# Remainder rows of an expert pair moved to partitions 0 and 64, and multiplied by two 64-row matmuls into two banks

### Which function is being tuned?

```python
def _L1_ffn_ref(x, gate_w, gate_b, w1, b1, w3, b3, w2, b2, sw1, sb1, sw3, sb3, sw2, sb2):
    xf = x.reshape(-1, D)                       # D = 128, H = 176, 8 experts
    scores = jax.nn.softmax(xf @ gate_w.T, axis=-1)
    _, idx = lax.top_k(scores + gate_b, K)      # K = 2
    w = jnp.take_along_axis(scores, idx, axis=-1)
    rw = jnp.zeros((T, E)).at[jnp.arange(T)[:, None], idx].add(w)
    h = jax.nn.silu((jnp.einsum('td,edh->teh', xf, w1) + b1) * (jnp.einsum('td,edh->teh', xf, w3) + b3))
    oe = jnp.einsum('teh,ehd->ted', h, w2) + b2
    y = jnp.einsum('te,ted->td', rw, oe)
    z = _expert(xf, sw1, sb1, sw3, sb3, sw2, sb2)
    return (y + z).reshape(shape)
```

### What was edited?

The order of the rows of a remainder chunk changes: 48 rows of the even expert and 16 of the shared one in partitions 0 to 63, 48 of the odd and 16 of the shared in 64 to 127. The second weights' remainder and its biases come by four DMAs, each with a range of rows, into a buffer `moved`. The columns of W1 and W3 for these chunks are copied by GpSimd, in five instructions, into the free buffer `pT`. In a join the remainder matmul of each half becomes two matmuls with 64 rows and 128 columns, one for each expert, on the upper and the lower rows of the array; they write two banks. The main matmuls and VectorE's additions are as before, but for the banks.

```diff
+MOVED_ROWS = ((0, 0, REM), (REM, 2 * REM, P // 2 - REM), (P // 2, REM, REM), (P // 2 + REM, P // 2 + REM, P // 2 - REM))
...
-            sp.dma_start(w[:, n0:], wpack[:, n0:]).then_inc(w_in1, 16)
+            sp.dma_start(w[:, n0:], wpack[:, n0:W_AT["W2rem"][0]]).then_inc(w_in1, 16)
+            for to, rows, n in MOVED_ROWS:
+                sp.dma_start(moved[to:to + n, :], wpack[rows:rows + n, b1_rest:]).then_inc(moved_in, 16)
...
         def late_bank(name, n):
-            return {"route": bank[3], "chunk": bank[(0, 3, 4, 5)[n % 4]], "turn_rw": bank[2], "join": bank[1 + n % 2]}[name]
+            return {"route": bank[3], "chunk": bank[(0, 3, 4, 5)[n % 4]], "turn_rw": bank[6]}[name]
+
+        def join_bank(n, odd):
+            return (bank[1], bank[2], bank[7], bank[6])[n % 2 * 2 + odd]
...
+                elif name == "sum3":
+                    pool.wait_ge(qk3_ready, 1)
+                    pool.wait_ge(w_in1, 16)
+                    pool.wait_ge(moved_in, 16 * len(MOVED_ROWS))
+                    for i, n3 in enumerate(("W1", "W3")):
+                        at, half = W_AT[n3][0] + NX * P, P // 2
+                        g.tensor_copy(view(pT, i * NR * P, [[P, NR], [half, 2], [1, REM]]), view(w, at, [[P, NR], [REM, 2], [1, REM]]))
+                        g.tensor_copy(view(pT, i * NR * P + REM, [[P, NR], [half, 2], [1, half - REM]]),
+                                      view(w, at + 2 * REM, [[P, NR], [half - REM, 2], [1, half - REM]]))
+                    g.tensor_scalar(moved_cols("b1", NX, NCH), moved_cols("b1", NX, NCH), 0.5, None, ALU.mult).then_inc(rest_ready, 1)
...
                         else:
                             e = 2 * n
-                            mm(o, chunk(hu[:, 3 * n + 2], c), wc("W2rem", e * E, (e + 2) * E), start=True, stop=False, skip_group_check=True)
                             for j in range(2):
-                                a = mm(o[:, j * E:(j + 1) * E], chunk(hu[:, 3 * n + j], c), wc("W2main", (e + j) * E, (e + j + 1) * E),
+                                rows = j * P // 2
+                                mm(join_bank(n, j)[:, c * E:(c + 1) * E], chunk(hu[rows:rows + P // 2, 3 * n + 2], c),
+                                   moved_cols("W2rem", (e + j) * E, (e + j + 1) * E, rows, rows + P // 2),
+                                   start=True, stop=False, skip_group_check=True, tile_position=(rows, 0))
+                            for j in range(2):
+                                a = mm(join_bank(n, j)[:, c * E:(c + 1) * E], chunk(hu[:, 3 * n + j], c), wc("W2main", (e + j) * E, (e + j + 1) * E),
                                        start=False, stop=True, skip_group_check=True)
```

More of the change, by code:

```diff
@@ L130 @@
           ("tk", TKN), ("WvT", E), ("WoT", E), ("query_mask", QI), ("sum_queries", MT), ("head_mask3", H1), ("earlier", NE * NE), ("half", P),
-          ("gamma1", 1), ("gamma2", 1), ("gamma3", 1), ("bdown", 1), ("b1", NCH), ("b3", NCH),
+          ("gamma1", 1), ("gamma2", 1), ("gamma3", 1), ("bdown", 1),
           ("fWq", E), ("fWdown", L), ("fWup", 2 * E), ("fWo", E), ("fWg", NE), ("fWe", NE * E),
           ("aWq", E), ("aWk", E), ("aWv", E), ("aWo", E), ("gateT", NE),
-          ("W1", NCH * P), ("W3", NCH * P), ("W2main", NX * E), ("W2rem", (NE + NSH) * E)]
+          ("W1", NCH * P), ("W3", NCH * P), ("W2main", NX * E), ("b1", NCH), ("b3", NCH), ("W2rem", (NE + NSH) * E)]
 R_COLS = [("bv", E), ("rv_first", D0), ("rv_last", D0), ("bo", E), ("fbq", E), ("fbkv", 2 * E), ("fbo", E),
@@ L167, in held_back, with moved_cols @@
             return signal, max(k, 0)
-        w = sb("w", P, W_N)
+        b1_rest = W_AT["b1"][0] + NX
+        w = sb("w", P, W_AT["W2rem"][0])
+        moved = sb("moved", P, W_N - b1_rest)
         r = sb("r", P, R_N)
+        def moved_cols(name, a, b, p0=0, p1=P):
+            at = W_AT[name][0] - b1_rest
+            return moved[p0:p1, at + a:at + b]
         def wc(name, a=0, b=None, p0=0, p1=P):
@@ L269, in build @@
         xo = sb("xo", P, C, E)
+        rest13 = pT[:].rearrange("p i c q -> p (i c q)")[:, 0:2 * NR * P].rearrange("p (w n) -> p w n", w=2)
         bank = [ctx.enter_context(nc.psum_tensor(f"bank{j}", [P, 512], F32)) for j in range(4)]
@@ L286, in build @@
         r_in, r_late_in, small_in = (sem(n) for n in ("r_in", "r_late_in", "small_in"))
+        moved_in, rest_ready = sem("moved_in"), sem("rest_ready")
         tv_in, pick_ready, tables_ready = sem("tv_in"), sem("pick_ready"), sem("tables_ready")
@@ L337, in late_bank, with hidden_bias @@
         def late_bank(name, n):
-            return {"route": bank[3], "chunk": bank[(0, 3, 4, 5)[n % 4]], "turn_rw": bank[2], "join": bank[1 + n % 2]}[name]
+            return {"route": bank[3], "chunk": bank[(0, 3, 4, 5)[n % 4]], "turn_rw": bank[6]}[name]
+        def join_bank(n, odd):
+            return (bank[1], bank[2], bank[7], bank[6])[n % 2 * 2 + odd]
         def late_before(name, n):
-            used = [p for p in LATE if p[0] in ("route", "turn_rw", "join") or p[0] == "chunk" and p[1] < NCH]
+            used = [p for p in LATE if p[0] == "route" or p[0] == "chunk" and p[1] < NCH]
             same = [p for p in used[:used.index((name, n))] if late_bank(*p) is late_bank(name, n)]
             return same[-1] if same else None
+        def hidden_bias(name, n):
+            q = IN_TURN[n]
+            return wc(name, q, q + 1) if q < NX else moved_cols(name, q, q + 1)
         def expert_place(by, p, c):
@@ L537, in rest @@
                         act.wait_ge(ab_ps, n + 1)
+                        if n == 2:
+                            act.wait_ge(rest_ready, 1)
                         act.wait_ge(*held_back(u_ready, n - 1))
                         act.activation(ha[:, n % 2], late_bank("chunk", n)[:, 0:S], idn, scale=0.5,
-                                       bias=wc("b1", IN_TURN[n], IN_TURN[n] + 1)).then_inc(a_ready, 1)
+                                       bias=hidden_bias("b1", n)).then_inc(a_ready, 1)
                     if 2 <= n < NCH and n % 2 == 0 or n == NCH:
@@ L993, in rest @@
                         dve.wait_ge(a_ready, n + 1)
-                        v.scalar_tensor_tensor(hu[:, n], late_bank("chunk", n)[:, S:2 * S], wc("b3", IN_TURN[n], IN_TURN[n] + 1), ha[:, n % 2],
+                        v.scalar_tensor_tensor(hu[:, n], late_bank("chunk", n)[:, S:2 * S], hidden_bias("b3", n), ha[:, n % 2],
                                                ALU.add, ALU.mult).then_inc(u_ready, 1)
@@ L1002, in rest @@
                 elif name == "join":
-                    src = late_bank("join", n)
                     dve.wait_ge(eo_ps, n + 1)
@@ L1011, in rest @@
                                     dve.wait_ge(eo_acc, (e - 1) * C + c + 1)
-                                v.scalar_tensor_tensor(xo[:, c], src[:, (c * 2 + e % 2) * E:(c * 2 + e % 2 + 1) * E], rw[:, c, e:e + 1],
+                                v.scalar_tensor_tensor(xo[:, c], join_bank(n, e % 2)[:, c * E:(c + 1) * E], rw[:, c, e:e + 1],
                                                        (xo if e else x3)[:, c], ALU.mult, ALU.add).then_inc(eo_acc, 1)
@@ L1016, in rest @@
                             dve.wait_ge(eo_acc, (NE - 1) * C + c + 1)
-                            v.tensor_tensor(xo[:, c], src[:, c * 2 * E:c * 2 * E + E], xo[:, c], ALU.add).then_inc(eo_acc, 1)
+                            v.tensor_tensor(xo[:, c], join_bank(n, 0)[:, c * E:(c + 1) * E], xo[:, c], ALU.add).then_inc(eo_acc, 1)
             turns("DVE", piece)
@@ L1328, in rest @@
                         bk, q = late_bank("chunk", n), IN_TURN[n]
-                        mm(bk[:, 0:S], wc("W1", q * P, q * P + P), xfT[:], start=True, stop=True)
-                        mm(bk[:, S:2 * S], wc("W3", q * P, q * P + P), xfT[:], start=True, stop=True).then_inc(ab_ps, 1)
+                        if n == 2:
+                            pe.wait_ge(rest_ready, 1)
+                        w1, w3 = (wc(i, q * P, q * P + P) if q < NX else rest13[:, i == "W3", (q - NX) * P:(q - NX + 1) * P] for i in ("W1", "W3"))
+                        mm(bk[:, 0:S], w1, xfT[:], start=True, stop=True)
+                        mm(bk[:, S:2 * S], w3, xfT[:], start=True, stop=True).then_inc(ab_ps, 1)
                 elif name == "turn_rw":
                     pe.wait_ge(rw_ready, 1)
-                    late_free("turn_rw", 0)
                     for c in range(C):
@@ L1337, in rest @@
                 elif name == "join":
-                    dst = late_bank("join", n)
-                    late_free("join", n)
+                    if n >= 2:
+                        pe.wait_ge(eo_acc, 2 * C * (n - 1))
                     if n == NP:
@@ L1345, in rest @@
                     for c in range(C):
-                        o = dst[:, c * 2 * E:(c + 1) * 2 * E]
                         if n == NP:
-                            mm(o[:, 0:E], chunk(rwT, c), b2s[:], start=True, stop=False)
```

(12 more changed lines are left out.)

### What did one profiled run look like?

How to read it: one execution, slowest core, us unless ns; L and a number is a source line. 1 busy time by engine, 2 the same in 40 slices (tenths; PEclk the granted TensorE clock), 3 DMA queues, 4 the chain that set the end, 5 groups by cost and what they waited for, 6 DMA issues and landing times.

```text
span 124.1 us, 2670 instructions; the slowest of 8 cores (122.1 to 124.1 us)
## 1 busy us (share of the span) xinstructions
PE 111.0 (89%) x1070; PEld 84.9 (68%) x1070; DVE 73.3 (59%) x191; ACT 50.3 (41%) x126; POOL 31.3 (25%) x57
## 2 busy tenths in 40 slices
PE   5999968999999999898999995889888799999991
PEld 2565746777767875586896882768445687789880
DVE  0530899464662817899996376741044288597861
ACT  4027079688887013111101461027911135853400
POOL 6209995000000000795771324300000200000000
PEclk9999999999999999999999999999999999999998
DMA  3356499980000000000000000000000000000001
GB/s 58 66 102 178 184 325 321 325 315 26 11 0 0 5 5 0 0 0 5 0 0 0 0 0 3 5 0 0 0 0 0 0 8 0 0 0 0 0 0 42
DMA packets 1486, 6.16 MB, mean 50 GB/s; under 512 B 185, under 2 KB 962, under 8 KB 1346
## 3 DMA queue, kind: packets, MB, share of 16 engines
q1 hardware_dynamic: 1250, 5.80, 15.5%
q10 hardware_dynamic: 224, 0.19, 0.7%
HBM read 5.86 MB, written 0.13 MB: 48 GB/s over the span
## 4 chain that ended last, share of the span: by engine, by line
PE 55%; issue 17%; DVE 16%; ACT 5%; DMA 2%; POOL 1%; POOLq 1%; DVEq 0%
PE bank L1379 6%; PE spread L1136 5%; PE bank L1115 5%; PE spread L1155 4%; PE bank L1225 3%; PE bank L1354 2%; PE bank L1356 2%; DMA xin<-x_in_dram 2%; PE bank L1329 2%; PE spread L1047 2%; PE bank L1330 2%; PE spread L1181 2%; ACT pm L478 2%; DVE nmx L753 2%; PE spread L1254 2%
## 5 line engine op out<-in xcount | busy, mean ns | idle before, releaser
L1379 PE MATMUL bank<-idle 128*128 128x256 f32 (+3 forms) x88 | 24.0, 407 | 3.6 <-POOL idle L558 1.3
L1379 PEld LDWEIGHTS bank<-idle 128*128 128x128 f32 x88 | 15.8, 208 | 11.6 <-issue 2.4
L753 DVE TENSOR_REDUCE nmx<-bank 128x2 f32<-128x512 f32 x16 | 10.3, 684 | 6.4 <-PE bank L1123 6.4
L478 ACT ACTIVATE pm<-bank,nmx 128x256 f32<-128x256 f32 x32 | 12.6, 487 | 3.3 <-DVE nmx L753 3.3
L1136 PE MATMUL spread<-w,pm 128*128 128x128 f32 x64 | 9.1, 280 | 1.5 <-ACT pm L478 1.4
L484 ACT ACTIVATE pT<-spread 128x512 f32<-128x512 f32 x16 | 8.9, 595 | 3.6 <-PE spread L1136 3.3
L1115 PE MATMUL bank<-kT,qbd 64*64 64x256 f32 x128 | 9.7, 388 | 0.0
L1136 PEld LDWEIGHTS spread<-w,pm 128*128 128x128 f32 x64 | 6.9, 141 | 2.6 <-ACT pm L478 2.2
L601 POOL TENSOR_TENSOR rs_b<-ve_b,expo 128x1 f32<-128x1 f32 x2 | 1.1, 570 | 29.7 <-DVE ve_b L799 29.1
L1123 PEld LDWEIGHTS bank<-tkw,qr 64*64 64x64 f32 x128 | 5.1, 133 | 1.9
L1155 PE MATMUL spread<-pT,tv 128*64 128x128 f32 x64 | 5.9, 286 | 0.2 <-DVE tv_left L693 0.2
(11 more groups left out here) (284 smaller groups left out, 236.8 us busy)
## 6 DMA issues: line engine op xcount, KB each, us to landing
w<-wpack_dram SPq DMA_DIRECT2D x1, 3944.0 KB, 17.1
tv<-rel_v_rows_dram SPq DMA_DIRECT2D x1, 736.0 KB, 7.1
r<-rpack_dram SPq DMA_DIRECT2D x1, 264.0 KB, 7.2
w<-wpack_dram SPq DMA_DIRECT2D x1, 263.0 KB, 3.2
r<-rpack_dram SPq DMA_DIRECT2D x1, 136.0 KB, 5.6
out_dram<-xo SPq DMA_DIRECT2D x2, 64.0 KB, 1.6
w<-wpack_dram SPq DMA_DIRECT2D x1, 125.0 KB, 3.6
w<-wpack_dram ACTq DMA_DIRECT2D x1, 125.0 KB, 4.7
```

The costliest lines, as they stand in the source:

```text
L478: a = act.activation(pm[:, s % 2, c, j], score_banks[s % 2][c][:, j * S:(j + 1) * S], exp, bias=nmx[:, i:i + 1])
L753: v.tensor_reduce(nmx[:, i:i + 2], score_banks[n % 2][c][:].rearrange("p (j k) -> p j k", j=2), AX_X, ALU.max, negate=True).then_inc(max_r ...
L1379: mm(bank_[:, 0:cols], idle[:, 0:P], idle[:, 0:cols], start=True, stop=True)
```

### How long did it take before?

| what | value |
|---|---|
| time, median of 3 runs | 125.87 us (125.72 to 127.21) |
| the profiled execution | 125.91 us, span of its slowest core 124.1 us |
| TensorE matmul busy | 111.0 us, 89% of the span |
| weight loads busy | 84.9 us, 68% |
| VectorE busy | 73.3 us, 59% |
| ScalarE busy | 50.3 us, 41% |
| GpSimd busy | 31.3 us, 25% |
| chain that ended last | PE 55%, issue 17%, DVE 16%, ACT 5% |

### What was predicted before the run?

TensorE was taken as the bound in the joins: eight halves at 0.2 to 0.4 us cost 1.6 to 3.2, less 0.4 and 0.3, so 0.9 to 2.5 us longer, nearer the low end: 127.0 us, range 124.7 to 128.1.

### Faster or slower?

The edit cost 1.0% of the run time.

The changed kernel takes 126.93 us (126.66 to 128.92, 6 runs), the kernel before in the same comparison 125.66 us (125.27 to 127.21). The ratio is 1.0101, with a 95% interval of 1.0073 to 1.0129: 1% slower, 0.9 to 1.6 us. The profiled execution took 128.92 us: its slowest core (127.1 us) has a gap of 2.49 us on the chain of waits at 21.53 us, and behind it a lower granted clock (0.91 in the mean of 20 to 40 us).

The account below looks back on a forecast made before the run.

Parts of the forecast that it names:

- TensorE bounds the joins: From 102.9 us on TensorE is the bound; in joins a half takes 0.43 us for the remainder, 0.44 for main passes.
- the pair runs side by side and saves 0.2 us per half: In each half of a join, four 64-row passes in pairs take 0.24 us, saving 0.2, 1.6 us over eight halves.
- going in and out costs 0.4 us: Changing TensorE's tile height costs 0.4 us for going in and out, paid once per half of a join.
- the way to a gain that the prediction named: In the joins, no drain between 128 and 64 rows and full overlap: 1.6 us less 0.4 gained, 124.7 us.
- the weight loads of the pair might not overlap: In a join's half, if 64-row loads don't overlap each other, the pair takes about 0.4 us and saves nothing.
- 0.7 us of it is hidden: 0.4 us for free first switches at joins one and four, 0.3 for TensorE's idle time ahead of join four.
- copies and loads cost nothing: GpSimd's copies fall in its idle stretch of 16 us; rearranged loads move as many bytes, early: nothing for either.

### Why was the prediction right?

The main cause of the 1% is the change of tile height in TensorE's array. A 64-row matmul between full-height ones costs about 0.2 us going in and 0.2 coming back, and the changed joins do that for each half of the tokens, eight times, to save 0.21 us each time. With the layout, the copies and the banks kept and the remainder matmuls at full height, the stretch of the hidden chunks and joins took 22.39 us, against 22.28 before the change and 23.22 after it.

1. That TensorE bounds the joins: right. The chain of waits shows 0.19 us more per half of a join; the second join is 0.37 us longer, the first only 0.21, as its first change of height is hidden (TensorE had just waited).
2. That the pair runs side by side and saves 0.2 us per half: right. With both matmuls put on the same 64 rows the pair took 0.64 instead of 0.42 us, and the stretch 24.94 instead of 23.22.
3. That going in and out costs 0.4 us: right, read beforehand from the 9-row bias matmuls of the last join (0.41 and 0.64 us where 0.22 and 0.44 were due). It holds for 64 rows too: the remainder pair takes 0.42 for 0.22 of work, the main passes 0.64 for 0.44. With all 64-row matmuls of a join ahead of the main ones, a join fell from 2.03 to 1.64 us. So the way to a gain that the prediction named, a change of height that costs nothing (124.7 us), did not come about. The Trainium skill, "TensorEngine Tiling (Array Packing)", section "Key Properties", says that changing the tiling mode, not just the tile, drains the engine; the traces agree that such a change costs time, 0.2 us each way. On the way back 0.11 of it is the weight load that no longer starts ahead (four main passes are busy for 0.71 us instead of 0.60).
4. That the weight loads of the pair might not overlap and take its gain away, which gave the range of 0.2 to 0.4 us per half: the upper end was too large. Four passes with four loads of 128 columns were through in 0.22 us net of the change of height, where 128-row loads with little to multiply had taken 0.52 for four. The measured cost is 0.19 per half. The loads of the two row halves overlap. "TensorEngine Tiling (Array Packing)" in the Trainium skill says in the same section that different tiles can load weights and multiply in parallel; this trace agrees.
5. That 0.7 us of it is hidden, 0.2 ahead of the first join, 0.2 ahead of the fourth and 0.3 of idle time swallowed there: right for the first join (0.17), too large for the fourth. The wait ahead of the fourth join vanished wholly, so its first change of height was not free: the last two joins with the wait between them went from 3.88 us (114.87 to 118.75) to 4.25 us (112.93 to 117.18), 0.37 for what would have been 0.76, so 0.39 was hidden there and not 0.5. The sum came close, 0.9 foreseen against 0.94 measured, partly by luck: eight halves at 0.19 are 1.52 and not 1.6, and 0.56 was hidden and not 0.7.
6. That copies and loads cost nothing: right for the copies, not shown for the loads. The copies take 1.64 us of GpSimd and end 16 us before their first use, and the stretch from the matmul just ahead of them to the first hidden chunk went from 17.28 to 17.32 us. The split loads act earlier, and no run separates them.

One slip lies in the range: a cost of 2.5 us on 125.9 gives 128.4 us, and the upper end given was 128.1.

The whole time moved by 1.27 us (0.9 to 1.6), the stretch by 0.94. The remaining 0.3 us stays open: the first hidden chunk starts at 97.06 to 99.06 us on the eight cores before and at 96.56 to 101.12 us after, so the part ahead of it, where the loads are split differently, scatters by far more than that.

### What carries over to other kernels?

Two short matmuls with half the rows, side by side, save half their time, but a change of tile height has its price on both sides; here 0.4 us against a gain of 0.21. Put all reduced-height work of a stage together, so that the price is paid once: eight passes behind one change took 0.64 us, where four took 0.42. Such grouping needs a bank for each open sum. And look at what runs behind the edited matmul: half of the price, 0.2 us, stood on matmuls that the change did not touch, 0.11 of it in a weight load that no longer started ahead.

### What did the runs show of the hardware that was not expected?

- Two sums open in one bank at once: with the 64-row matmuls of both halves ahead of the main ones, what the first half had pending was lost when the second half's matmul started the same bank anew, although it wrote other columns. The Trainium skill, "PSUM — Partial Sum Buffer", section "The four PSUM rules", says that the second opening clears the first group's bits, so that its next matmul overwrites; the run agrees: its output differs from the reference by 0.17764 of the reference's norm, and the reference computed without the experts' remainder share for the first 128 tokens differs by 0.17764 too (without that of the second 128 it would be 0.17746). Whoever groups such matmuls to save height changes needs a bank for each open sum.
- With the joins 0.4 us shorter, as their 64-row matmuls all came first, the chain passed to VectorE (rows of 0.40, 1.03, 0.39 and 0.60 us in a line), TensorE waited for it ahead of the fourth and the last join, and the stretch was 22.11 us, only 0.17 below the kernel before. It seems that shorter joins alone can't bring this part much lower; no run tested it.
